# One kernel, two layers: a gated scan and a ternary product; its opening reordered for four x tiles at a time

## The chip, the cores and the metric

The kernel runs on one core of one Trainium2 chip. The metric is device time in microseconds for one execution, from the first to the last instruction of the program and what lies around it. Engines are called TensorE (PE in the profile, PEld for its weight loads), VectorE (DVE), ScalarE (ACT), GpSimd (POOL) and SyncE (SP). SyncE computes nothing and issues DMAs.

## The reference

x is 2 x 8192 x 512 in float32. The program has two parts, each with a layer norm ahead of it and behind it, and a residual sum.

```
n = layernorm(x)
z = sigmoid(n @ W_z + b_z);  h~ = n @ W_h + b_h          # W_z = [W_zf | W_zs], W_h = [W_hf | W_hs], 512 x 512
h[t] = (1 - z[t]) * h[t-1] + z[t] * h~[t]                # scan over the 8192 steps of a sequence
y = sigmoid(h @ W_g + b_g) * h
t = x + layernorm(y)
xh = layernorm(t) @ Hadamard(512)
q = clip(round(xh / s), -8, 7) * s,   s = max|xh| of the row / 7
w = ternary(weight),  scale = mean|weight| of the row
out = t + layernorm(q @ w.T)
```

The biases are not zero: b_z has values near 2 and -2, the others are small.

## The kernel before

**Tiles.** x is cut into 128 tiles of 128 rows by 512 (N = 128). Four tiles, of one sequence, make a group; groups of the two sequences take turns. Tiles are called k, and a step of eight tiles (`BODY`) has two groups. A ring in SBUF (`x_ring`) holds 32 tiles; a load brings one group (1 MB).

**Slots.** Each engine runs its own program over slots s. `run` calls `ahead(s)` and then `slot(s)`; slots -5 to 23 are written out, the rest of the middle is a loop over eight slots, and the end is written out again. The offsets at the top of the file say which tile an operation takes in slot s: x norm and its halves take tile s + 4 (`XN`, `XH`, `XL`), x statistics s + 6 (`XS`), the gate s - 4 (`G`), the second part of the program s - 9 to s - 14. The order of an engine's work is thus written by hand, and the engines meet at semaphores. One DMA queue is fed by SyncE and another by ScalarE.

**Products.** A float32 product is made of three float16 products: the operand is split in a high and a low half (`x_hi`, `x_lo`), and the weights too (`hi_half`, `lo_half`). For each s TensorE makes twelve matmuls of 128x512 for z (`z_product`, bank Z), twelve for h~ (`h_product`, bank H) and, from s = 4 on, twelve for the gate (`gate_product`, bank G). These are called z(s), h(s) and gate(s - 4) below. All go through the helper `three`, line 951. The product z(s) works on four tiles at once, transposed: s takes one block of 128 output columns out of a group's 512 time steps. So z(0) to z(3) need tiles 0 to 3, and z(4) needs tiles 4 to 7.

**Way of an x tile.** `x_stats` (VectorE, L831), `bn_aggr` in `batch` (VectorE, L801), the chain `rstds` (GpSimd, L387 to L398; a power is at L389), `norm_x` (ScalarE, L527, from the ring into a PSUM bank), `x_hi` (ScalarE, L586), `x_lo` (VectorE, L849), and `x_transposed` (a DMA transpose from SyncE, L289). Each transpose waits for the one before it.

**Way of the weights.** They land in `raw_w`, which lies in the buffer of y. For W_z and W_h each: squares (ScalarE, L468, one piece of 128x2048), column norms by a product with ones (TensorE `norm`, L894), a power-of-two scale for each column (VectorE `powers`, L666 and L668), the scaling (VectorE `scale`, L674, four blocks), the high half (ScalarE `hi_half`, L472, one piece), the low half (VectorE `lo_half`, L680, one piece), and the scale row turned to a column (TensorE `column`, L901). For W_h the square of b_h is added to the norm. All this is spread over `ahead(-4)` to `ahead(0)` in between x tiles 0 to 3. W_g is treated alike in `ahead(0)` to `ahead(4)`, multiplied first by the row scales (L726) and then by the column scales (L674). The ternary weights are made in `ahead(5)` to `ahead(9)`.

**Loads.** SyncE issues group 0 of x, then waits for W_h before it issues group 1. ScalarE issues W_z, W_h, biases, W_g and the Hadamard block.

Of the kernel before, what the change touches and what calls it, by code (L numbers as in the profile page):

```python
# [19 lines left out]
F32 = mybir.dt.float32  # L20
# [3 lines left out]
ACT = mybir.ActivationFunctionType  # L24
# [28 lines left out]
STATS0 = -LX  # L53


def sandwich(nc, x, W_zf, b_zf, W_hf, b_hf, W_zs, b_zs, W_hs, b_hs, W_g, b_g, weight, had, out):
# [5 lines left out]
    FIRST, LOOP0 = -LX, 24  # L62
# [15 lines left out]
    def in_batch(s):  # L78

        return not isinstance(s, int) or s < N - LF  # L80
# [23 lines left out]
    with ExitStack() as ctx:  # L104
# [35 lines left out]
        lt = sb("less_than", [P, D], F32)  # L140
# [18 lines left out]

        st = sb("bn_stats", [P, 4, 6], F32)  # L160
# [35 lines left out]
        squares = sem("squares")  # L196
# [55 lines left out]
        def _(sp):  # L252
# [26 lines left out]
            def x_transposed(k, kj):  # L279
# [3 lines left out]
                if after(k, 1):  # L283
                    sp.wait_ge(xT_in, k * 16)
# [3 lines left out]
                src = xs[:, kj % 2, :, :].rearrange("p h d -> p (h d)")  # L288
# [22 lines left out]
            def slot(s):  # L311
                if active(s + QD):
                    levels_transposed(s + QD)
                if active(s + XD):
# [9 lines left out]

            def first_loads(s):

                if s == FIRST:
                    load(0, 0)
                    sp.wait_ge(got_h, 32)
                    load(0, 1)  # L330
                if s in range(-3, 7, 2) or s == 9:
                    step, c = (1 + (s + 3) // 4, (s + 3) % 4 // 2) if s < 7 else (held - 1, B - 1)
                    if (step, c) == (1, 0):
                        sp.wait_ge(got_g, 16)
# [4 lines left out]

            for s in range(FIRST, LAST + 1):  # L340
                first_loads(s)
                slot(s)
# [5 lines left out]
        def _(gp):  # L348
# [5 lines left out]
            chain = 5  # L354

# [90 lines left out]
        def _(act):  # L446
            def halves(dst, first, second, done):

                for n, w in enumerate((first, second)):
                    act.dma_start(dst[:, :, n * D // 2:(n + 1) * D // 2],  # L450
                                  w.rearrange("(k p) n -> p k n", p=P)).then_inc(done, 16)

            halves(raw_w[:, :, 0:D], W_zf, W_zs, got_z)
            halves(raw_w[:, :, D:2 * D], W_hf, W_hs, got_h)
# [18 lines left out]

            def ahead(s):
                if s == -4:
                    act.wait_ge(got_z, 32)
                    square(0, raw_w[:, :, 0:D], sq_z)
                if s == -3:
                    act.wait_ge(got_h, 32)
                    square(1, raw_w[:, :, D:2 * D], sq_h)  # L480
                    hi_half(0, raw_w[:, :, 0:D], wz_hi)
                if s == -2:
                    hi_half(1, raw_w[:, :, D:2 * D], wh_hi)
                if s == 0:
                    act.wait_ge(cols, 1)
                if s == 1:
                    act.dma_start(raw_f, weight.rearrange("(k p) n -> p k n", p=P)).then_inc(got_f, 16)
                    act.wait_ge(cols, 3)
                    square(2, raw_g[:, :, :], sq_g)
                if s == 3:  # L490
                    hi_half(2, raw_g[:, :, :], wg_hi)
# [594 lines left out]
```

## Time and profile before

| | |
|---|---|
| timed, median of 3 runs | 1338.23 us (1338.2 to 1339.14) |
| profiled execution, its own time | 1340.56 us |
| its span | 1338.6 us |
| TensorE busy | 1251.0 us, 93% |
| VectorE busy | 1148.6 us, 86% |
| ScalarE busy | 1038.7 us, 78% |
| GpSimd busy | 1042.3 us, 78% |
| first x product | at 41.46 us |

"Busy" is the time in which an engine executes an instruction. "Idle before" is the time that an engine spent waiting ahead of an instruction; an arrow names what ended the wait. The granted clock is the share of full speed that TensorE had in a stretch: 1.00 is 2.4 GHz, 0.50 is 1.2 GHz. Times in the timeline are counted from the start of the span.

### The profile page before, as it was taken

To read this page: it belongs to the slowest core of one execution; us is meant where nothing else is said; L and a number is where in the kernel's file an instruction comes from. 1 tells how busy PE (TensorE), PEld (TensorE's weight loads), DVE (VectorE), ACT (ScalarE), POOL (GpSimd) and SP (SyncE) were. 2 spreads that over 40 slices of the span, in tenths; PEclk is the share of its full clock that TensorE was granted. 3 is DMA by queue.
4 is the path that set the end of the run, shared out by engine and by line. 5 is a ranking of instruction groups with operands and counts; after the bars stand their busy time and mean duration, and the time that the engine had idled before them with its cause. 6 is when DMAs were issued, how large, how long until landed. Compare 5 with 4: busy or idle time off the path is not lost. (4 is left out here: it accounts for less than half of the span.)

```text
span 1338.6 us, 27055 instructions
## 1 busy us (share of the span) xinstructions
PE 1251.0 (93%) x6621; PEld 633.8 (47%) x6741; DVE 1148.6 (86%) x2655; ACT 1038.7 (78%) x1822; POOL 1042.3 (78%) x2166
## 2 busy tenths in 40 slices
PE   1789999999999999999999999999999999999853
PEld 0335554555555555555555555554545454545431
DVE  4686899999999999999999999999999999887763
ACT  4445888888888888888888888888888888887763
POOL 2313788888888888888888888888888888888664
PEclk9989999999999999999999999999999999999997
DMA  7622345655544455555544555555445554443221
GB/s 214 166 63 63 73 94 136 121 139 119 140 117 107 119 138 119 136 121 134 122 109 117 131 125 130 127 128 129 114 109 125 129 125 98 94 107 64 68 62 57
DMA packets 368410, 153.51 MB, mean 115 GB/s; under 512 B 332124, under 2 KB 334568, under 8 KB 368360
## 3 DMA queue, kind: packets, MB, share of 16 engines
q1 hardware_dynamic: 364736, 148.43, 47.9%
q10 hardware_dynamic: 3624, 4.53, 1.1%
q8 instruction: 17, 0.28, 0.1%
q14 instruction: 33, 0.27, 0.1%
HBM read 38.08 MB, written 33.55 MB: 54 GB/s over the span
## 5 line engine op out<-in xcount | busy, mean ns | idle before, releaser
L951 PE MATMUL bankZ<-xT,wz_hi 128*128 128x512 f16 x1024 | 308.1, 383 | 19.7 <-DMA xT<-x_split 19.7
L951 PE MATMUL bankH<-xT,wh_hi 128*128 128x512 f16 x1024 | 304.6, 379 | 0.0
L518 ACT ACTIVATE bankG<-bankG,raw_biases,inverse_scales 128x512 f32<-128x512 f32 x128 | 96.2, 752 | 149.6 <-PE bankG L951 149.6
L951 PE MATMUL bankG<-h_hi,wg_hi 128*128 128x512 f16 x512 | 194.6, 380 | 3.6 <-DVE h_lo L758 2.6
L951 PE MATMUL bankZ<-xT,wz_lo 128*128 128x512 f16 x512 | 195.6, 382 | 0.0
L951 PE MATMUL bankG<-h_lo,wg_hi 128*128 128x512 f16 x512 | 194.8, 380 | 0.0
L951 PE MATMUL bankG<-h_hi,wg_lo 128*128 128x512 f16 x512 | 194.8, 380 | 0.0
L951 PE MATMUL bankH<-xT,wh_lo 128*128 128x512 f16 x512 | 194.0, 379 | 0.0
L424 POOL TENSOR_SCALAR q<-q_plus_magic 128x512 bf16<-128x512 f32 x128 | 191.7, 1498 | 0.0
L559 ACT ACTIVATE q_plus_magic<-bankK,magic,q_inverse 128x512 f32<-128x512 f32 x128 | 99.6, 778 | 74.8 <-DVE q_inverse L817 74.8
L951 PEld LDWEIGHTS bankH<-xT,wh_hi 128*128 128x128 f16 x1024 | 100.3, 98 | 121.1 <-issue 0.5
L843 DVE TENSOR_TENSOR_SCAN h_scaled<-one_minus_z,h_scaled,bankH 128x512 f32<-128x512 f32 x120 | 152.2, 1268 | 0.6
L389 POOL TENSOR_TENSOR rsqrt<-var_eps,minus_half 128x4 f32<-128x4 f32 (+2 forms) x147 | 140.3, 954 | 11.5
L951 PEld LDWEIGHTS bankZ<-xT,wz_hi 128*128 128x128 f16 x1024 | 100.7, 98 | 101.7 <-issue 17.3
L767 DVE SCALAR_TENSOR_TENSOR bankF<-bankF,w_row 128x512 f32<-128x512 f32 x128 | 89.4, 698 | 61.6 <-PE bankF L967 61.6
L967 PE MATMUL bankF<-ternary,qT 128*128 128x512 bf16 x393 | 108.6, 387 | 34.7 <-ACT ffn_normed L593 28.2
L806 DVE TENSOR_REDUCE absmax<-bankK 128x1 f32<-128x512 f32 x128 | 88.5, 692 | 32.8 <-PE bankK L1021 17.3
L836 DVE SCALAR_TENSOR_TENSOR bankH<-bankH,h_bias,z 128x512 f32<-128x512 f32 x128 | 96.0, 750 | 17.7 <-PE bankH L951 17.5
L387 POOL TENSOR_TENSOR var_eps<-mean_var,eps 128x4 f32<-128x4 f32 (+2 forms) x147 | 29.6, 201 | 104.3 <-DVE mean_var L801 82.1
L545 ACT ACTIVATE z<-bankZ,z_bias,z_scale 128x512 f32<-128x512 f32 x128 | 99.5, 777 | 12.2 <-PE bankZ L951 12.2
L568 ACT ACTIVATE tn<-x_ring,minus_mean_rstd,rstd 128x512 f32 (+1 forms) x128 | 103.8, 811 | 0.4 <-POOL minus_mean_rstd L398 0.4
L593 ACT ACTIVATE ffn_normed<-bankF,minus_mean_rstd,rstd 128x512 f32<-128x512 f32 x128 | 98.6, 771 | 5.7 <-POOL minus_mean_rstd L398 4.9
(148 smaller groups left out, 3014.8 us busy)
## 6 DMA issues: line engine op xcount, KB each, us to landing
x_ring<-in_x SPq DMA_DIRECT2D x32, 1024.0 KB, 5.8
out_dram<-x_ring SPq DMA_DIRECT2D x128, 256.0 KB, 2.2
xT<-x_split SPq DMA_TRANSPOSE x128, 3.2
qT<-q SPq DMA_TRANSPOSE x128, 2.4
tT<-t_split SPq DMA_TRANSPOSE x118, 3.1
raw_g<-in_W_g ACTq DMA_DIRECT2D x1, 1024.0 KB, 10.7
x_ring<-in_weight ACTq DMA_DIRECT2D x1, 1024.0 KB, 7.2
y<-in_W_zf ACTq DMA_DIRECT2D x1, 512.0 KB, 6.9
```

What stands on the lines that cost most here:

```text
L389: gp.tensor_tensor(rt[:, cols_], ve[:, cols_], mhalf[:, cols_], ALU.pow).then_inc(pool, 1)
L424: gp.tensor_scalar(q16[:, :], qv[:, :], MAGIC, None, ALU.subtract).then_inc(q_ready, 1)
L518: nc.scalar.activation(pG[:, :], pG[:, :], ACT.Sigmoid, bias=raw_b[:, 2, b:b + 1], scale=inv[:, 2, b:b + 1]).then_inc(gate_ready, 1)
L545: nc.scalar.activation(z_sb[:, :], pZ[:, :], ACT.Sigmoid, bias=z_bias[:, 0, b:b + 1], scale=z_scale[:, 0, b:b + 1]).then_inc(z_ready, 1)
L559: nc.scalar.activation(qv[:, :], pK[:, :], ACT.Identity, bias=magic[:, 0:1], scale=qi[:, kj:kj + 1]).then_inc(qv_ready, 1)
L568: nc.scalar.activation(tn[:, :], x_tile(k), ACT.Identity, bias=nb[:, bj, 2:3], scale=rs[:, bj, 2:3]).then_inc(tn_ready, 1)
L593: nc.scalar.activation(fn[:, :], pF[:, :], ACT.Identity, bias=nb[:, bj, 3:4], scale=rs[:, bj, 3:4]).then_inc(fn_ready, 1)
L767: v.scalar_tensor_tensor(pF[:, :], pF[:, :], 1.0, w_row[:, :], ALU.mult, ALU.mult, accum_out=y_sum[:, 1, :]).then_inc(f_ready, 1)
L836: v.scalar_tensor_tensor(pH[:, :], pH[:, :], h_bias[:, b:b + 1], z_sb[:, :], ALU.add, ALU.mult).then_inc(zh_ready, 1)
L843: v.tensor_tensor_scan(hs[:, c, b, :], a_sb[:, :], pH[:, :], 0.0 if first else hs[:, c, b, D - 1:D], ALU.mult, ALU.add).then_inc(h_ready, 1)
L951: last = nc.tensor.matmul(ps[:, :], *operands[n], start=n == 0, stop=n == 3 * NB - 1)
L967: last = nc.tensor.matmul(pF[:, :], qT[:, p, b * P:(b + 1) * P], tern[:, b, :], start=b == 0, stop=b == NB - 1)
```

## The change

The opening is no longer spread over slots -5 to -1. Each engine has a function `opening()`, run once, and the slots begin at 0.

- **Tiles 0 to 7** get statistics and scales in two batches of four (`first_stats`, `first_batch`, `first_rstds`), in small tiles of their own. Tiles 0 to 3 are normed and split within the opening, tiles 4 and 5 at the end of slot 1 and tiles 6 and 7 at the end of slot 2 (`first_tiles`). They use three PSUM banks, and the halves go to four places (`x_bank`, `x_halves`), so that the four transposes of a group don't wait for each other.
- **Weights** are squared, scaled and split block by block (128x512), each block with a semaphore count of its own. W_h's squares are made by GpSimd. W_g's two scalings become one instruction for each block in slot 3; its squares take the row scale in ScalarE's activation, and its high half is made in slot 4.
- **Loads**: SyncE issues x group 0, W_z, W_h, x group 1, the four transposes, W_g and x group 2, in this order and in one queue. ScalarE keeps the biases, the Hadamard block and, in slot 1, the ternary weights. Within a slot SyncE now issues its transposes ahead of a load.

```diff
-STATS0 = -LX
+OPEN = 8
+STATS0 = OPEN - LX
-    FIRST, LOOP0 = -LX, 24
+    FIRST, LOOP0 = 0, 24
+    def first_tiles(s):
+        return (2 * s + 2, 2 * s + 3) if isinstance(s, int) and 1 <= s <= NB // 2 else ()
+    def opened(k):
+        return isinstance(k, int) and k < OPEN
+        def x_bank(k):
+            return (pA, pK, pG, pA, pA, pK, pA, pK)[k] if opened(k) else pA
+        def x_halves(k, kj):
+            if opened(k):
+                return (xs[:, 0, :, :], xs[:, 1, :, :], ts[:, :, :], tT[:, 0, :, :])[k % NB]
+            return xs[:, kj % 2, :, :]
 # SyncE, x_transposed
-                if after(k, 1):
+                if NB <= k < OPEN:
+                    sp.wait_ge(xT_in, NB * 16)
+                elif k >= OPEN:
                     sp.wait_ge(xT_in, k * 16)
...
+            def opening():
+                load(0, 0)
+                halves(raw_z, W_zf, W_zs, got_z)
+                halves(raw_h, W_hf, W_hs, got_h)
+                load(0, 1)
+                for k in range(NB):
+                    x_transposed(k, k)
+                sp.dma_start(raw_g[:, :, :], W_g.rearrange("(k p) n -> p k n", p=P)).then_inc(got_g, 16)
+                sp.wait_ge(x_in[0], 16)
+                load(1, 0)
             def first_loads(s):
-                if s == FIRST:
-                    load(0, 0)
-                    sp.wait_ge(got_h, 32)
-                    load(0, 1)
...
             for s in range(FIRST, LAST + 1):
-                first_loads(s)
                 slot(s)
+                first_loads(s)
 # GpSimd
+            def first_rstds(n):
+                four = slice(n * NB, (n + 1) * NB)
+                gp.wait_ge(mv_open, n + 1)
+                gp.tensor_tensor(ve0[:, :], mv0[:, four, 1], eps0[:, :], ALU.add).then_inc(pool_open, 1)
...
+                gp.tensor_tensor(rt0[:, :], ve0[:, :], mhalf[:, :], ALU.pow).then_inc(pool_open, 1)
...
+            def opening():
+                first_rstds(0)
+                gp.wait_ge(got_h, 32)
+                for b in range(NB):
+                    gp.tensor_tensor(sq_h[:, b, :], raw_h[:, b, :], raw_h[:, b, :], ALU.mult).then_inc(squares_h, 1)
+                first_rstds(1)
 # ScalarE
+            def opening():
+                act.wait_ge(got_z, 32)
+                for b in range(NB):
+                    nc.scalar.activation(sq_z[:, b, :], raw_z[:, b, :], ACT.Square).then_inc(squares, 1)
+                for k in range(NB):
+                    norm_x(k, k, None, None)
+                    x_hi(k, k)
+                hi_half(0, raw_z, wz_hi)
+                hi_half(1, raw_h, wh_hi)
...
+                    for b in range(NB):
+                        nc.scalar.activation(sq_g[:, b, :], raw_g[:, b, :], ACT.Square, scale=g_rows[:, b:b + 1])\
+                            .then_inc(squares, 1)
-                if s == 3:
+                if s == 4:
                     hi_half(2, raw_g[:, :, :], wg_hi)
 # VectorE
+            def opening():
+                for k in range(NB):
+                    first_stats(k)
+                first_batch(0)
+                ve_.wait_ge(got_brow, 32)
+                link(v.scalar_tensor_tensor(b_row[:, :], b_row[:, :], 2.0, b_row[:, :], ALU.mult, ALU.mult))
+                link(v.tensor_scalar(b_row[:, :], b_row[:, :], TINY, None, ALU.max))
+                ve_.wait_ge(norms, 1)
+                powers(0, rows[:, 0, :], pZ[:, :])
+                for b in range(NB):
+                    if b % 2 == 0:
+                        x_lo(b // 2, b // 2)
+                    scale_block(0, b, raw_z, rows[:, 0, :])
+                for k in (2, 3):
+                    x_lo(k, k)
+                lo_half(0, raw_z, wz_hi, wz_lo)
+                ve_.wait_ge(norms, 2)
+                link(v.scalar_tensor_tensor(rows[:, 1, :], pH[:, :], 2.0 * D, b_row[:, :], ALU.mult, ALU.add))
+                powers(1, rows[:, 1, :], rows[:, 1, :])
+                for b in range(NB):
+                    scale_block(1, b, raw_h, rows[:, 1, :])
+                z_columns()
+                lo_half(1, raw_h, wh_hi, wh_lo)
+                h_columns()
+                for k in range(NB, OPEN):
+                    first_stats(k)
+                first_batch(1)
+                ve_.wait_ge(cols, 2)
...
                 if s == 3:
-                    scale(2, raw_g, rows[:, 0, :])
+                    ve_.wait_ge(scale_row, 3)
+                    for b in range(NB):
+                        v.scalar_tensor_tensor(raw_g[:, b, :], raw_g[:, b, :], g_rows[:, b:b + 1], rows[:, 0, :],
+                                               ALU.mult, ALU.mult).then_inc(scaled, 1)
 # the slots of ScalarE and VectorE end with
+                for k in first_tiles(s):
+                    norm_x(k, k, None, None)       # VectorE: x_lo(k, k)
+                    x_hi(k, k)
 # TensorE
+            def opening():
+                pe.wait_ge(consts, 2)
+                pe.wait_ge(idents, 2)
+                norm(0, pZ, sq_z, squares)
+                column(0, pF, 0)
+                pe.wait_ge(got_b, 80)
+                nc.tensor.transpose(pT[:, 0:P], b_blocks[:, :], ident[:, :]).then_inc(b_ps, 1)
+                norm(1, pH, sq_h, squares_h)
+                column(1, pY, 1)
+                pe.wait_ge(weights, 1)
```

## Rows read from the trace of the kernel before

**Rows 1.** The page, part 1: busy us, share of the span, instructions.
```profile
PE 1251.0 (93%) x6621; PEld 633.8 (47%) x6741; DVE 1148.6 (86%) x2655; ACT 1038.7 (78%) x1822; POOL 1042.3 (78%) x2166
```
**Rows 2.** Windows: length, busy of PE, PEld, DVE, ACT, POOL; clock, DMA, GB/s.
```profile
70.00:71.00 1.00, 0.00 (x0) 0.00 (x0) 0.90 (x3) 0.97 (x2) 0.00 (x0) 0.50 1.04 202
80.00:90.00 10.00, 10.00 (x49) 4.61 (x48) 9.69 (x20) 4.11 (x7) 2.11 (x8) 1.00 0.26 73
700.00:800.00 100.00, 99.47 (x541) 51.00 (x551) 91.00 (x211) 84.17 (x150) 86.00 (x169) 1.00 0.53 127
```
**Rows 3.** Waits of TensorE, 0 to 110 and 80 to 1250 us: total, times, longest.
```profile
PE bankZ L951 <- DMA xT<-x_split: 19.7, 2, 13.6
...
PE bankG L951 <- DVE h_lo L758: 2.6, 1, 2.6
```
**Rows 4.** Timeline, 41 to 80 us: start, duration, instruction, count, idle before.
```profile
41.46 1.01 PE L951 MATMUL bankZ<-xT,wz_hi 128*128 128x512 f16 x2 [13.61 <-DMA xT<-x_split]
...
46.28 0.59 PE L951 MATMUL bankH<-xT,wh_hi 128*128 128x512 f16 x2
...
49.15 0.76 DVE L836 SCALAR_TENSOR_TENSOR bankH<-bankH,h_bias,z 128x512 f32<-128x512 f32 x1 [5.48 <-PE bankH L951]
...
50.02 1.22 DVE L843 TENSOR_TENSOR_SCAN h_scaled<-one_minus_z,bankH 128x512 f32<-128x512 f32 x1
...
51.46 0.59 PE L951 MATMUL bankH<-xT,wh_hi 128*128 128x512 f16 x2
...
71.94 1.03 PE L951 MATMUL bankZ<-xT,wz_hi 128*128 128x512 f16 x2 [6.07 <-DMA xT<-x_split]
...
76.89 0.60 PE L951 MATMUL bankH<-xT,wh_hi 128*128 128x512 f16 x2
...
79.48 0.38 PE L951 MATMUL bankG<-h_hi,wg_hi 128*128 128x512 f16 x1
```
**Rows 5.** Timeline of VectorE and ScalarE, 7 to 27 us.
```profile
7.42 0.69 DVE L831 BATCH_NORM_STATS2 bn_stats<-x_ring 128x6 f32<-128x512 f32 x1
...
9.21 1.91 ACT L468 ACTIVATE h_lo<-y 128x2048 bf16<-128x2048 f32 x1 [3.49 <-DMA y<-in_W_zs]
...
16.91 0.69 DVE L666 TENSOR_SCALAR scale_rows<-bankZ 128x512 int32<-128x512 int32 x1
...
18.09 2.50 DVE L674 TENSOR_TENSOR y<-y,scale_rows 128x512 f32<-128x512 f32 x4
...
25.09 0.67 DVE L698 SCALAR_TENSOR_TENSOR scale_rows<-bankH,q_plus_magic 128x512 f32<-128x512 f32 x1
...
26.72 2.50 DVE L674 TENSOR_TENSOR y<-y,scale_rows 128x512 f32<-128x512 f32 x4
```
**Rows 6.** SyncE's timeline, a window, and landings of the first twelve x transposes.
```profile
0.73 11.86 SPq L260 DMA_DIRECT2D x_ring<-in_x  x2
...
3.00:11.00 8.00, 0.00 (x0) 0.00 (x0) 1.74 (x8) 3.27 (x3) 1.99 (x9) 1.00 1.07 362
...
DMA to landing us min/median/max: 3.1/3.1/9.0
```
**Rows 7.** GpSimd's power, grouped (busy, mean ns, idle), and ScalarE's timeline.
```profile
L389 POOL TENSOR_TENSOR rsqrt<-var_eps,minus_half 128x4 f32<-128x4 f32 x109 | 113.1, 1037 | 8.5
...
31.07 0.76 ACT L527 ACTIVATE bankA<-x_ring,minus_mean_rstd,rstd 128x512 f32<-128x512 f32 x1
...
32.35 0.78 ACT L527 ACTIVATE bankK<-x_ring,minus_mean_rstd,rstd 128x512 f32<-128x512 f32 x1
```
**Rows 8.** GpSimd's 128x256 sum, grouped, and GpSimd and VectorE in the timeline.
```profile
L407 POOL TENSOR_TENSOR butterfly<-tn 128x256 f32<-128x256 f32 x118 | 86.2, 731 | 0.0
...
37.77 2.33 POOL L398 TENSOR_TENSOR minus_mean_rstd<-minus_mean_rstd 128x1 f32<-128x1 f32 x1
...
1262.92 1.50 POOL L424 TENSOR_SCALAR q<-q_plus_magic 128x512 bf16<-128x512 f32 x1
...
1263.39 0.69 DVE L763 TENSOR_TENSOR x_ring<-x_ring,ffn_normed 128x512 f32<-128x512 f32 x1 [0.26 <-ACT ffn_normed L593]
```

More of the change, by code:

```diff
@@ L313, in slot @@
                     levels_transposed(s + QD)
[L314 removed]
+                if active(s + XD) and not opened(s + XD):
                     x_transposed(s + XD, (s + XD) % BODY)
+                for k in first_tiles(s):
+                    x_transposed(k, k)
                 if active(s + TD) and not wide(s + TD):
@@ L323, in slot, with halves @@
                         refill(step, c)
-            def first_loads(s):
-                if s == FIRST:
-                    load(0, 0)
-                    sp.wait_ge(got_h, 32)
-                    load(0, 1)
[L331 to L334, printed above, removed]
+            def halves(dst, first, second, done):
+                for n, w in enumerate((first, second)):
+                    sp.dma_start(dst[:, :, n * D // 2:(n + 1) * D // 2],
+                                 w.rearrange("(k p) n -> p k n", p=P)).then_inc(done, 16)
+            def opening():
[4 more added lines that the diff above has]
+                for k in range(NB):
+                    x_transposed(k, k)
+                sp.dma_start(raw_g[:, :, :], W_g.rearrange("(k p) n -> p k n", p=P)).then_inc(got_g, 16)
+                sp.wait_ge(x_in[0], 16)
+                load(1, 0)
+            def first_loads(s):
+                if s in range(1, 11, 2):
+                    step, c = 1 + (s + 1) // 4, (s + 1) % 4 // 2
                     if (step, c) == (held - 1, B - 1):
@@ L446, in _ @@
         def _(act):
[L447 to L454, printed above, removed]
+            for n, b in enumerate((b_hf, b_hs)):
+                act.dma_start(b_row[:, n * D // 2:(n + 1) * D // 2],
+                              b.rearrange("(a n) -> a n", a=1).broadcast_to([P, D // 2])).then_inc(got_brow, 16)
             act.wait_ge(consts, 1)
@@ L603, in slot @@
             def slot(s, j):
-                if active(s + XN):
+                if active(s + XN) and not opened(s + XN):
                     norm_x(s + XN, (j + XN) % BODY, s + XN - LX, (j + XN - LX) % BODY)
@@ L609, in slot @@
                     ffn_spread(s + FV, j + FV - LF)
-                if active(s + XH):
+                if active(s + XH) and not opened(s + XH):
                     x_hi(s + XH, (j + XH) % BODY)
@@ L864, in slot @@
                     levels_max(s + QM)
-                if active(s + XL):
+                if active(s + XL) and not opened(s + XL):
                     x_lo(s + XL, (j + XL) % BODY)
@@ L873, in slot @@
                     t_lo(s + TL, (j + TL) % BODY)
-                if active(s + XS):
+                if active(s + XS) and not opened(s + XS):
                     x_stats(s + XS, (j + XS) % BODY, s)
@@ L883, in slot @@
                     scan(s + SC, (j + SC) % BODY // NB, (j + SC) % NB)
+                for k in first_tiles(s):
+                    x_lo(k, k)
+            opening()
             run(ve_, slot, ahead)
@@ L889, in _, with norm @@
         def _(pe):
-            def norm(n, ps, sq):
-                pe.wait_ge(squares, n + 1)
+            def norm(n, ps, sq, done):
                 for b in range(NB):
+                    pe.wait_ge(done, (n == 2) * NB + b + 1)
                     last = nc.tensor.matmul(ps[:, :], ones16[:, :], sq[:, b, :], start=b == 0, stop=b == NB - 1)
@@ L909, in ahead @@
             def ahead(s):
[L910 to L923 removed]
                 if s == 2:
[L925 removed]
+                    norm(2, pG, sq_g, squares)
                 if s == 3:
```

187 lines of the change are left out of this document (87 added, 100 removed).

## The prediction, made blind

> **What bounds the kernel now.** The page's busy shares come first: TensorE is busy 1251.0 of 1338.6 us [rows 1]. Then the windows: it is full from 80 us on, 10.00 of 10 us from 80 to 90 and 99.47 of 100 from 700 to 800, where VectorE has 91.00 [rows 2]. So nothing that happens beside TensorE after 80 us shortens the run, and each us by which the same TensorE work starts earlier is a us off the end. Next TensorE's waits [rows 3]: up to 110 us the z products wait twice for transposes, 19.7 us together; from 80 to 1250 us there is one wait of 2.6 us. Last, the timeline, which shows the two places where time is lost [rows 4]: the first z product starts at 41.46 us, and that of slot 4, z(4), at 71.94 after 6.07 us of idling. In that idling the granted clock fell to 0.50, the 1.2 GHz level [rows 2], so z(4) takes 76.89 - 71.94 = 4.95 us, where the twelve products of h(4) right behind it take 79.48 - 76.89 = 2.6 at full clock.
>
> The cause of the first is the order on VectorE and ScalarE: weights and x tiles share one chain of slots, each x tile waits for statistics of its own, z(0) needs four tiles, and ScalarE and the low halves work on the weights in pieces of 128x2048 [rows 5].
>
> **Loads.** Before, x group 0 is read at 7.42, W_z at 9.21 [rows 5], and W_h is in at 12.2, where SyncE, which waits for it, issues its second load (both are issued by 0.73 + 11.86 = 12.6, the second in 0.4) [rows 6]. That is 3.15 MB and the bias rows' 0.26; at the 362 GB/s of 3 to 11 us [rows 6] it is 9.4 us, so the stream began at 2.8. In one queue x is first: 1.05 + 0.26 MB, 3.6 us: x at 6.4. As many bytes lie ahead of the end of W_z and of W_h as before: 9.3 and 12.2. x group 1 is in at 15.1. Issued at 12.2 before, it held the first transpose back, 9.0 us from issue to landing, where the median is 3.1 [rows 6]; now the first transpose is issued at 14, nearly behind it. W_g goes behind the first four transposes.
>
> **Part 1, up to z(0).** Statistics four at 0.65 and the aggregates 0.5: 9.5. GpSimd's chain of five steps has 1.04 in the power of four columns [rows 7], the other steps put at 0.25 each: 11.5. ScalarE: four squares for one piece of 1.91 [rows 5], 0.1 more for each of the three cuts, from 9.3 to 11.5; then an x pair (norm, high half) every 1.28 (31.07 to 32.35) [rows 7]: x_hi(0) done at 13.0, x_hi(3) at 17.0, and the four W_z high halves at 0.5 by 19.1. TensorE has the z norm at 12.1. From there on VectorE is the chain:
> - powers of W_z: 18.09 - 16.91 = 1.2 [rows 5]
> - four scale blocks and four x_lo, at 2.50 / 4 = 0.62 each [rows 5]: 5.0
> - four W_z low halves at 0.62: 2.5
> - W_h's row: 26.72 - 25.09 = 1.6 [rows 5]
> - its four transposes, which stand ahead of z(0) on TensorE: 1.1
>
> 12.1 + 1.2 + 5.0 + 2.5 + 1.6 + 1.1 = 23.5, against 41.46: 18.0 earlier. The x pairs on ScalarE keep ahead of the x_lo. The fourth x_lo is done at 18.3, its transpose is issued by 19.0 and lands at 22.1: covered by 1.4 us.
>
> **GpSimd's squares of W_h.** No row shows its 128x512 product. From two sides: two 128x256 sums at 0.73 are 1.5, and the narrowing of 128x512 takes 1.50 [rows 8], so four from 12.2 end at 18.2 undisturbed. But an operation on one column that GpSimd began with W_h's low halves on VectorE (two SBUF operands) stood 2.33 us, as long as these [rows 8]. The scale blocks and low halves are of that kind. If it slips in behind single ones, the squares end at about 19.5; if it waits out both pairs of scale blocks and all low halves, at 22.3. VectorE asks for the norm at 20.8, and TensorE adds 0.5. So they cost 0 to 2.0; nearer to neither, I take 1.0.
>
> The other way round, VectorE's sum at 1263.39, with two SBUF operands, began inside GpSimd's narrowing of 1.50 us (from 1262.92) and took 0.69, no more than W_h's scale blocks do [rows 8, 5]. So VectorE is charged nothing.
> "SBUF — State Buffer" of the Trainium skill, section "Who interferes with whom", says otherwise: whichever of the two starts first has the shared ports for its whole instruction, and the other fully blocks. The trace agrees where VectorE was first and not where GpSimd was. By the rule VectorE's chain would pay for the squares as well, which is rival 2.
>
> **Part 2, z(0) to h(1).** z(0) at the low clock is 46.28 - 41.46 = 4.8 [rows 4]: 28.3. Beside it VectorE scales W_h 2.5 (25.0), sets z's columns 0.8, W_h's low halves 2.5 (28.3, just in time for h(0)), h's columns 0.8, and then the second four statistics and aggregates, 3.0: 32.1. Only then does it take h(0), ready at 30.9; product and scan are 0.8 and 1.2 [rows 4]. h(1) starts at 34.1, against 51.46: 17.4 earlier. 0.6 are given back to the statistics that stand ahead of slot 0.
>
> **Part 3, h(1) to gate(0).** Tiles 4 to 7 go in pairs behind slots 1 and 2. VectorE, when h(1) ends (36.7): z\*h and scan 2.0 (38.9), x_lo of 4 and 5 1.2, W_g's powers 1.2, the low half of h and the statistics of tile 8 1.2 (42.6); h(2) is there at 42.9; z\*h and scan 2.0 (45.0), x_lo of 6 and 7 1.2: 46.2. Transpose 7 is issued at 46.9 and lands at 50.0. h(3) ends at 48.5, so 1.5 of the 6.07 us of idling are left: z(4) at 50.0, against 71.94: 21.9 earlier. SyncE's load of slot 1 (1 MB) is moved between transposes 5 and 6; issued at 41.6 it is over by 47.5, ahead of transpose 7. The granted clock was down by 70 us, four us into the idling [rows 2]; after 1.5 us I expect it up, so that z(4) takes 2.6 and not 4.95.
> Next late is VectorE. W_g takes one fused pass (four at 0.7) where it took two in slots 0 and 3, but it lies in slot 3: 2.8, then aggregate, low half, statistics 1.5, z\*h and scan 2.0, to 52.4; then W_g's low halves 2.6 and aggregate, x_lo(8), h's low half 1.5: 56.4. TensorE is ready for the first gate product at 50.0 + 5.2 = 55.2 and waits 1.2: gate(0) at 56.5, against 79.48: 23.0 earlier.
>
> **Part 4, after.** VectorE stands to TensorE as before, the program of the slots is the same, and TensorE is full [rows 2]: nothing more is won or lost. Table load, biases and identity lie under the loads. SyncE has transposes ahead of loads within a slot now; where TensorE doesn't wait for them [rows 3] that is worth nothing.
>
> **Sum.** 18.0 (z(0)) - 0.6 + 4.5 (z(4)) + 2.3 (clock) - 1.2 (gate) = 23.0, less 1.0 for the held squares: 22.0. The profiled execution took 1340.56 us with a span of 1338.6 and would take 1318.6. The median of the timed runs, 1338.23, is 2.3 lower: **1316.2 us**.
>
> **Rivals.**
> 1. *The transposes bind.* Four at a time have no row; before, one behind 1 MB took 9.0 us [rows 6]. If the fourth does (19.0 + 9.0), z(0) is at 28.0, 4.5 later, all of it kept: 1320.7. Against it: the load ahead is over at 15.
> 2. *GpSimd holds VectorE too.* Four squares of 1.5 in turn with four scale blocks put the last x_lo at 22.3 in place of 18.3. The chain is 4.0 later, but the squares then no longer bind (1.0 back): 1319.2. For it: the rule; against it: the sum at 1263.39, though the narrowing reads one operand and a square two.
> 3. *Given back in slots 4 to 9.* VectorE has 9.69 busy in 80-90 [rows 2]; with less slack it can't feed TensorE, and half of what part 3 wins (5.6) comes back as waits: 1319.
> 4. *Slower.* The loop settles at another offset of GpSimd against VectorE, in which an operation held as in [rows 8] makes TensorE wait in each slot. Some 100 slots follow slot 24; from 0.22 us a slot (of 1251.0 / 128 = 9.8) the 22 us are used up, 0.3 makes 1346. Against it: VectorE has 9 us in 100 to spare [rows 2].
> 5. *It doesn't do what it says.* x isn't ahead of the weights and is read at 7.4 as before: the pairs start 1 us later, under the powers; 1317.
>
> **Chances.** Forecast 0.55 (1313.5 to 1318.5), rival 1 0.12, rival 2 0.14, rival 3 0.12, rival 4 0.02, rival 5 and the rest 0.05. The range, 1312 to 1322.5: below, all squares in time, no wait at the gate, z(0) another 2 us earlier; above, rival 1 or 2 and 2 to 3 us of small waits. 0.2% is 2.7 us, about what a measurement of this kernel can tell. Faster 0.97, same 0.01, slower 0.02: only rival 4 costs as much as was won.
>
> **What would show it.** x statistics from 6.4; z(0) at 23.5 to 25.5; h(1) at 34 to 36; z(4) at 50 to 52, the granted clock 1.00 there; gate(0) at 56.5 to 58.5; of the squares some over 2 us. It is wrong if z(0) is later than 27, if z(4) waits over 4 us with the clock at 0.50, or if TensorE's windows after 80 us are under 9.9 of 10.

## The result, and the profile after

The changed kernel takes 1322.95 us (median of four runs, 1322.33 to 1324.23), the kernel before beside it 1338.68 (1338.2 to 1339.56). The ratio is 0.988, with an interval of 0.9867 to 0.9892: 15.7 us faster. The profiled execution took 1323.57 us with a span of 1321.8; it is to be held against 1340.56 and 1338.6, so by the profiles the gain is 17.0, by the spans 16.8. The sum had said 22.0. The sign was right, the size was not, and the time is 0.45 us above the range's upper end.

The markers of the timeline tell where. The forecast's column is the prediction's, in which 1.0 us for held squares was taken off only in the sum.

| Start of, us | before | forecast | after |
|---|---|---|---|
| statistics of x (x has landed) | 7.42 | 6.4 | 8.88 |
| W_z's squares (W_z has landed) | 9.21 | 9.3 | 13.62 |
| powers of W_z's norms | 16.91 | 12.1 | 16.58 |
| W_h's row | 25.09 | 20.8 | 26.42 |
| z(0), first z product | 41.46 | 23.5 | 28.99 |
| h(1) | 51.46 | 34.1 | 38.99 |
| z(4) | 71.94 | 50.0 | 55.27 |
| h(4) | 76.89 | 52.6 | 57.87 |
| gate(0) | 79.48 | 56.5 | 60.89 |

z(0) is 12.5 us earlier, z(4) 16.7, h(4) 19.0, gate(0) 18.6. By the start of VectorE's scans, the lead is then between 18.4 and 18.6 in all slots from 4 to 28, and 17.0 at slot 118. So there are two questions: why z(0) is 5.5 us later than forecast, and what takes 1.6 us between slot 28 and slot 118, where TensorE is as full as before.

The page of the changed kernel, parts 1 and 3. The first line answers [rows 1]; the second is the queue that brings instructions (packets, MB, share), which had 33 packets and 0.27 MB before.

```profile
PE 1250.3 (95%) x6621; PEld 632.1 (48%) x6741; DVE 1142.5 (86%) x2647; ACT 1039.9 (79%) x1836; POOL 1030.8 (78%) x2116
...
q14 instruction: 87, 0.71, 0.2%
```

TensorE's busy time is that of before to 0.7 us: all that was won is idle time. Windows of the changed kernel, with the columns of [rows 2], and the wait for transposes [rows 3]:

```profile
3.00:4.00 1.00, 0.00 (x0) 0.00 (x0) 0.00 (x0) 0.17 (x1) 0.00 (x0) 1.00 0.49 114
...
3.00:11.00 8.00, 0.00 (x0) 0.00 (x0) 2.12 (x4) 0.17 (x1) 0.00 (x0) 1.00 0.89 287
50.00:60.00 10.00, 8.15 (x38) 3.54 (x37) 9.90 (x21) 7.58 (x12) 2.33 (x9) 1.00 0.86 241
...
80.00:90.00 10.00, 10.00 (x54) 5.26 (x52) 7.09 (x15) 6.62 (x12) 3.89 (x16) 1.00 0.42 132
700.00:800.00 100.00, 99.42 (x539) 50.81 (x549) 91.40 (x213) 84.43 (x150) 86.89 (x170) 1.00 0.54 125
```
```profile
PE bankZ L1031 <- DMA xT<-tT: 1.9, 1, 1.9
```

The idling ahead of z(4) is down from 6.07 to 1.9 us and the granted clock stays at 1.00 in 50 to 60. From 80 us on the windows look like those of before. From 3 to 11 us, however, 287 GB/s come in, where [rows 6] has 362.

Timeline of the changed kernel's opening on VectorE, ScalarE and GpSimd, which answers [rows 5]:

```profile
8.88 2.47 DVE L761 BATCH_NORM_STATS2 first_stats<-x_ring 128x6 f32<-128x512 f32 x4 [7.06 <-DMA x_ring<-in_x]
...
13.62 2.19 ACT L696 ACTIVATE h_lo<-y 128x512 bf16<-128x512 f32 x4 [10.45 <-DMA y<-in_W_zs]
...
16.58 0.69 DVE L741 TENSOR_SCALAR scale_rows<-bankZ 128x512 int32<-128x512 int32 x1 [3.77 <-PE bankZ L988]
17.30 0.65 DVE L743 TENSOR_SCALAR scale_rows<-scale_rows 128x512 int32<-128x512 int32 x1
...
16.64 5.11 POOL L420 TENSOR_TENSOR h_lo<-y 128x512 bf16<-128x512 f32 x4 [2.36 <-DMA y<-in_W_hs]
...
18.48 2.37 DVE L748 TENSOR_TENSOR y<-y,scale_rows 128x512 f32<-128x512 f32 x2
...
21.37 1.52 DVE L748 TENSOR_TENSOR y<-y,scale_rows 128x512 f32<-128x512 f32 x2
...
24.02 2.48 DVE L753 TENSOR_TENSOR wz_lo<-y,wz_hi 128x512 f16<-128x512 f32 x4
...
26.42 0.68 DVE L805 SCALAR_TENSOR_TENSOR scale_rows<-bankH,q_plus_magic 128x512 f32<-128x512 f32 x1
```

Two things are to be seen. Each load lands late: 8.88 for 6.4, 13.62 for 9.3, 16.64 for 12.2. And GpSimd's four squares end at 21.75, long before VectorE wants the norm at 26.42, so nobody waits for them; but VectorE's pair of scale blocks that lies beside them takes 2.37 us, the next 1.52, where [rows 5] has 2.50 for four, and the second operation of the powers takes 0.65 where it took 0.43.

TensorE's timeline, which answers [rows 4]:

```profile
28.99 1.06 PE L1031 MATMUL bankZ<-xT,wz_hi 128*128 128x512 f16 x2
...
38.99 0.60 PE L1031 MATMUL bankH<-xT,wh_hi 128*128 128x512 f16 x2
...
55.27 0.60 PE L1031 MATMUL bankZ<-xT,wz_hi 128*128 128x512 f16 x2 [1.85 <-DMA xT<-tT]
...
57.87 0.59 PE L1031 MATMUL bankH<-xT,wh_hi 128*128 128x512 f16 x2
...
60.89 0.39 PE L1031 MATMUL bankG<-h_hi,wg_hi 128*128 128x512 f16 x1 [0.27 <-DVE h_lo L851]
```

z(4) takes 57.87 - 55.27 = 2.6 us, as forecast, where it took 4.95.

In the kernel before, VectorE waited for the bias rows too:

```profile
15.72 0.69 DVE L690 SCALAR_TENSOR_TENSOR q_plus_magic<-q_plus_magic 128x512 f32<-128x512 f32 x1 [1.96 <-DMA q_plus_magic<-in_b_hs]
```

They were issued at 6.98 and 7.38 and came only at 15.7, just ahead of the powers at 16.91.

### The profile page after: what moved, and what is told of

The parts are those of the page before. It is cut to its first block and busy times, and to the rows that moved or that the text cites. A ratio compares the mean times of both kernels' runs of the same rounds, so it can differ in the third digit from the quotient of the medians.

```text
span 1321.8 us, 26992 instructions
## 1 busy us (share of the span) xinstructions
PE 1250.3 (95%) x6621; PEld 632.1 (48%) x6741; DVE 1142.5 (86%) x2647; ACT 1039.9 (79%) x1836; POOL 1030.8 (78%) x2116
## 5 line engine op out<-in xcount | busy, mean ns | idle before, releaser
L458 POOL TENSOR_TENSOR rsqrt<-var_eps,minus_half 128x4 f32<-128x4 f32 (+3 forms) x139 | 135.9, 978 | 10.9
L638 ACT ACTIVATE squares_out<-bankF,mean_var 128x512 bf16<-128x512 f32 x128 | 86.6, 676 | 27.2 <-POOL mean_var L427 26.4
```

The costliest lines, as they stand in the source:

```text
L458: gp.tensor_tensor(rt[:, cols_], ve[:, cols_], mhalf[:, cols_], ALU.pow).then_inc(pool, 1)
```

## The experiments

Each kernel was timed in three to five rounds beside the kernel before, four executions of each variant and ten of e6; the medians of the kernel before were 1339.09 (beside e1 to e4) and 1339.28 (beside e6 to e9). Span, markers, "loop" and q14 come from one profiled execution of each. "Ratio" is against the kernel before beside it. The medians of most variants lie within 2 us of each other while single runs of one of them spread by up to 6, so what they settle they settle by markers of the traces. The spread comes in part from the end of the run: after 1225 us TensorE waits now and then, and the granted clock falls to 0.50 in other places each time. For that reason the column "loop" reads the loss between slots 28 and 118 alone: the time from scan 28 to scan 118, less what it is in the kernel before (856.49 us).

| Kernel | median (range) | ratio (interval) | span | x | powers | z(0) | gate(0) | loop | q14 |
|---|---|---|---|---|---|---|---|---|---|
| before | 1338.68 | 1 | 1338.6 | 7.42 | 16.91 | 41.46 | 79.48 | 0 | 33 |
| after | 1322.95 (1322.33 to 1324.23) | 0.988 (0.9867 to 0.9892) | 1321.8 | 8.88 | 16.58 | 28.99 | 60.89 | 1.59 | 87 |
| e1 | 1324.4 (1321.2 to 1326.03) | 0.989 (0.9872 to 0.9908) | 1319.4 | 6.24 | 16.14 | 28.33 | 60.42 | 1.63 | 87 |
| e2 | 1323.2 (1321.66 to 1326.23) | 0.9873 (0.9855 to 0.9891) | 1324.4 | 8.92 | 16.23 | 28.44 | 61.77 | 1.89 | 87 |
| e3 | 1322.22 (1320.28 to 1323.04) | 0.9865 (0.9847 to 0.9882) | 1321.2 | 9.20 | 16.80 | 27.82 | 59.73 | 2.3 | 87 |
| e4 | 1322.15 (1320.25 to 1325.15) | 0.9872 (0.9849 to 0.9895) | 1320.3 | 8.84 | 16.58 | 29.0 | 61.23 | 0.01 | 33 |
| e6 | 1343.14 (1341.47 to 1347.2) | 1.0027 (1.0015 to 1.0038) | 1345.4 | 7.54 | 18.45 | 42.71 | 79.45 | 3.69 | 88 |
| e7 | 1321.91 (1320.24 to 1322.41) | 0.9864 (0.9848 to 0.9881) | 1319.8 | 6.51 | 12.66 | 27.03 | 58.94 | 3.32 | 87 |
| e8 | 1318.62 (1317.21 to 1321.43) | 0.9849 (0.983 to 0.9868) | 1315.4 | 6.52 | 12.56 | 25.86 | 57.77 | 0.01 | 33 |
| e9 | 1330.71 (1330.13 to 1332.18) | 0.9931 (0.9914 to 0.9947) | 1330.3 | 8.95 | 16.16 | 30.86 | 67.67 | 2.45 | 87 |

### e1: the bias rows behind the others

Theory A for the late loads: the two loads that spread half a bias row each (1 KB) over 128 partitions, at 0.73 us the first on ScalarE's queue, slow the whole stream. Rival B: one queue for x and weights is slower than two.

```diff
 # ScalarE
-            for n, b in enumerate((b_hf, b_hs)):
-                act.dma_start(b_row[:, n * D // 2:(n + 1) * D // 2],
-                              b.rearrange("(a n) -> a n", a=1).broadcast_to([P, D // 2])).then_inc(got_brow, 16)
...
+            act.wait_ge(x_in[0], 16)
+            for n, b in enumerate((b_hf, b_hs)):
+                act.dma_start(b_row[:, n * D // 2:(n + 1) * D // 2],
+                              b.rearrange("(a n) -> a n", a=1).broadcast_to([P, D // 2])).then_inc(got_brow, 16)
```

> The changed kernel, but ScalarE issues the two broadcast loads of the bias row behind all its other loads and only when x group 0 is in; they stood first. After the change x was read at 8.88 us, W_z squared from 13.62, and 2 to 5 us moved 50 to 200 GB/s. Theory A (the bias rows at the head slow the start of the stream): the full rate is there some 2 us earlier, x at 6.7, W_z at 11.5, z(0) at 26.9 instead of 28.99, the time about 2 us less, 1321. Rival B (it is the single queue that is slow to start and to signal): x at 8.3 to 8.9, z(0) within 0.5 of 28.99, 1323.

Windows and VectorE's timeline of e1:

```profile
3.00:4.00 1.00, 0.00 (x0) 0.00 (x0) 0.00 (x0) 0.00 (x0) 0.00 (x0) 1.00 1.03 393
...
3.00:11.00 8.00, 0.41 (x1) 0.10 (x1) 2.85 (x8) 1.19 (x3) 1.55 (x5) 1.00 1.07 362
```
```profile
14.96 0.69 DVE L794 SCALAR_TENSOR_TENSOR q_plus_magic<-q_plus_magic 128x512 f32<-128x512 f32 x1 [5.83 <-DMA q_plus_magic<-in_b_hs]
...
16.14 0.69 DVE L742 TENSOR_SCALAR scale_rows<-bankZ 128x512 int32<-128x512 int32 x1
```

The stream is back at the 362 GB/s of before, x is in at 6.24 (forecast 6.4) and W_z's squares begin at 9.81 (9.3). So the bias rows at the head are what made x and W_z late. W_h is another matter: GpSimd's squares, which wait for it, begin at 15.77, only 0.9 us earlier; e7 comes back to that. Of theory A's 2 us almost nothing arrives (z(0) at 28.33, not 26.9), because VectorE now waits 5.83 us for those rows: its two operations on them stand ahead of the powers, which start at 16.14 for 16.58. The median isn't lower than that of the changed kernel.

### e2: the weights on a queue of their own

```diff
 # SyncE
                 load(0, 0)
-                halves(raw_z, W_zf, W_zs, got_z)
-                halves(raw_h, W_hf, W_hs, got_h)
+                sp.wait_ge(got_h, 32)
                 load(0, 1)
 # ScalarE, behind the bias rows
+            for dst, pair, done in ((raw_z, (W_zf, W_zs), got_z), (raw_h, (W_hf, W_hs), got_h)):
+                for n, w in enumerate(pair):
+                    act.dma_start(dst[:, :, n * D // 2:(n + 1) * D // 2],
+                                  w.rearrange("(k p) n -> p k n", p=P)).then_inc(done, 16)
```

> The changed kernel, but ScalarE's queue loads W_z and W_h (behind the two bias rows), and SyncE loads x group 1 when W_h is in, as before the change. Rival B (the single queue): x at 7.4 and W_z at 9.2 to 9.5 as before, z(0) at 24.7, 1319. Theory A (the bias rows): both come 2 us later than before the change, x at 9.5, W_z at 11.3, z(0) at 26.7, 1321.

Windows of e2:

```profile
3.00:4.00 1.00, 0.00 (x0) 0.00 (x0) 0.00 (x0) 0.00 (x0) 0.00 (x0) 1.00 1.14 115
...
3.00:11.00 8.00, 0.00 (x0) 0.00 (x0) 2.08 (x4) 1.49 (x2) 0.00 (x0) 1.00 1.01 275
```

x at 8.92, squares at 13.27, 275 GB/s: as late as in the changed kernel, and W_z 2 us later than theory A had it. B falls. In the slow us from 3 to 4 the DMA engines move 115 GB/s, where they move 393 without the bias rows (e1). What holds them isn't shown: their busy share in that us is 1.14 here, 0.49 in the changed kernel and 0.18 in e3 (with 59 GB/s).

### e3: GpSimd writes a constant in place of W_h's squares

The column norms of W_h are left out. The question is whether GpSimd's squares hold VectorE (rival 2) or cost nothing.

```diff
-                    gp.tensor_tensor(sq_h[:, b, :], raw_h[:, b, :], raw_h[:, b, :], ALU.mult).then_inc(squares_h, 1)
+                    gp.memset(sq_h[:, b, :], 0.01).then_inc(squares_h, 1)
```

> The changed kernel, but in place of W_h's squares GpSimd writes a constant there (left out: the column norms of W_h), which reads nothing from SBUF. In the changed kernel two scale blocks took 2.37 us and the next two 1.52, where 1.24 is the undisturbed pair, and a 0.43 us operation took 0.65. Theory C (GpSimd's squares, reading two operands, hold VectorE): all blocks take 0.62, the column transposes and z(0) come 1.6 us earlier, at 27.4; time 1321.3. Rival D (VectorE is slowed by something else, such as the loads landing in the same rows): the blocks take as long as now, z(0) at 28.9, 1323.

VectorE's timeline of e3:

```profile
17.53 0.60 DVE L743 TENSOR_SCALAR scale_rows<-scale_rows 128x512 int32<-128x512 int32 x1
...
18.65 1.28 DVE L748 TENSOR_TENSOR y<-y,scale_rows 128x512 f32<-128x512 f32 x2
...
20.45 1.28 DVE L748 TENSOR_TENSOR y<-y,scale_rows 128x512 f32<-128x512 f32 x2
```

Both pairs take 1.28, where the changed kernel has 2.37 and 1.52. From the powers to z(0) it is 27.82 - 16.80 = 11.02 us, in the changed kernel 28.99 - 16.58 = 12.41: VectorE was held for 1.4 us. That is clear of the scatter: where the squares are as in the changed kernel and nothing else in this stretch differs, it is 12.42 in e4, 12.21 in e2 and 12.19 in e1. C holds, z(0) at 27.82 for its 27.4. The second operation of the powers, with one operand, is stretched by the constant's writing too (0.60 for 0.43), so 1.4 is a little less than the whole hold: by the stretches of the changed kernel it is 1.09 + 0.24 + 0.22 = 1.6. The squares are held in turn: the first, beside an operation that reads a PSUM bank, took 1.04 us, the two that met scale blocks 1.49 and 1.48. gate(0) is 1.2 earlier; the median is only 0.7 lower, as this execution loses 0.7 more in the loop.

### e4 and e6: where the loop of VectorE's instructions lies

The lead shrinks within the loop of 12 turns of eight slots. VectorE's timeline there, first in the changed kernel:

```profile
388.59 0.70 DVE L860 SCALAR_TENSOR_TENSOR bankF<-bankF,w_row 128x512 f32<-128x512 f32 x1 [1.62 <-issue]
```

and the same instruction of the same turn in the kernel before:

```profile
405.75 0.70 DVE L767 SCALAR_TENSOR_TENSOR bankF<-bankF,w_row 128x512 f32<-128x512 f32 x1 [0.42 <-PE bankF L967]
```

"issue" is time in which the engine waited for nothing that the profile shows. With the 87 packets of the instruction queue this makes theory E: the changed program is shorter ahead of the loop (539 instructions of VectorE in place of 567; in the trace scan 24 is VectorE's instruction 604 in place of 632), the loop's start lies elsewhere in what is fetched, and at each jump back instructions have to be fetched again. "Runtime: NRT & Kernel Launch" of the Trainium skill, section "Instruction fetch mechanics", has the mechanism: fetching ahead is sequential, and a jump to instructions that are no longer held stands until they have come. It gives 256 instructions for 16 KiB; an estimate from that is 64 bytes each. A packet of the instruction queue here is 0.71 MB / 87 = 8.2 KB, by that estimate 128 instructions. The rival: VectorE's and GpSimd's work meets otherwise in the loop since the opening has changed (rival 4's place).

e4 puts 28 writes of one column, which cost nothing to TensorE's schedule, into slots 12 to 15, ahead of the loop, so that it starts at instruction 567 again. e6 puts 100 of them (into a tile that is free there) ahead of the loop of the kernel before: 667, which is 539 + 128.

```diff
 # e4, VectorE of the changed kernel; e6 the same in the kernel before, ten in each of slots 12 to 21
+                if s in (12, 13, 14, 15):
+                    for n in range(7):
+                        v.memset(spare[:, (s - 12) * 7 + n:(s - 12) * 7 + n + 1], 0.0)
```

> The changed kernel with 28 one-column memsets more on VectorE, in slots 12 to 15 (0.06 us each, where VectorE is busy 6 to 7 of 10 us), so that its loop starts as far into its program as before the change (instruction 567 for 539). After slot 28 the changed kernel loses 1.6 us against the kernel before, 0.13 at each turn of the loop, VectorE stands 1.6 us at each turn without a wait, and the instruction queue has 87 packets for 33. Theory E (where the loop lies in VectorE's program decides what has to be fetched again at each turn): the packets go back to 35 to 45, the drift is gone, 1321.4. Rival F (the drift comes from the engines' offsets against each other, from the shorter opening): drift and packets as in the changed kernel, 1323.

> The kernel before the change with 100 one-column memsets more on VectorE in slots 12 to 21 (0.06 us each, where TensorE is full and VectorE has room), which puts the start of its loop at instruction 667 instead of 567: 128 further than the changed kernel's 539, and 128 instructions of 64 bytes are the 8192 bytes of a packet of the instruction queue. Theory E (a place in steps of 8192 bytes decides): the kernel before now shows what the changed one does, about 87 packets on the instruction queue, VectorE standing 1.6 us at each turn, 1.6 us lost from slot 28 to 118, 1340. Rival (it is the shorter program or the new opening): packets stay at about 33, time 1338.5, plus what the memsets cost.

VectorE's timeline and the instruction queue of e4, then of e6:

```profile
387.52 0.70 DVE L864 SCALAR_TENSOR_TENSOR bankF<-bankF,w_row 128x512 f32<-128x512 f32 x1 [0.41 <-PE bankF L1051]
...
q14 instruction: 33, 0.27, 0.1%
```
```profile
407.14 0.70 DVE L770 SCALAR_TENSOR_TENSOR bankF<-bankF,w_row 128x512 f32<-128x512 f32 x1 [1.65 <-issue]
...
q14 instruction: 88, 0.72, 0.2%
```

In the changed kernel VectorE stands for 1.3 to 1.6 us ahead of this instruction at each of the 11 jumps back (at some the profile puts the wait down to TensorE); in the kernel before it waits 0.42 at most there. In e4 the standing is gone, the packets are 33 again, and the loop loses 0.01 us. In e6 both are there in a kernel that has nothing of the change: its scan 28 starts at 299.36 (299.39 without the writes), and from there to scan 118 it loses 3.69 us, more than twice what was expected; the median is 1343.14 for 1340, and the ratio, 1.0027, has an interval that lies above 1. That is E, shown both ways, and the rival falls. The table agrees: the three kernels with 33 packets (before, e4, e8) lose 0.01 us at most, the seven with 87 or 88 lose 1.59 to 3.69. That the place counts in steps of 128 instructions rests on these three starts (539 and 667 bad, 567 good) and isn't tested further. In e4 the median gained 0.8, less than the spread of its runs; its span gained 1.5.

### e7: the bias rows late, and used late

e1 with VectorE's two operations on the rows moved behind W_z's low halves.

```diff
 # VectorE, beside e1's edit
                 first_batch(0)
-                ve_.wait_ge(got_brow, 32)
-                link(v.scalar_tensor_tensor(b_row[:, :], b_row[:, :], 2.0, b_row[:, :], ALU.mult, ALU.mult))
-                link(v.tensor_scalar(b_row[:, :], b_row[:, :], TINY, None, ALU.max))
                 ve_.wait_ge(norms, 1)
...
                 lo_half(0, raw_z, wz_hi, wz_lo)
+                ve_.wait_ge(got_brow, 32)
+                link(v.scalar_tensor_tensor(b_row[:, :], b_row[:, :], 2.0, b_row[:, :], ALU.mult, ALU.mult))
+                link(v.tensor_scalar(b_row[:, :], b_row[:, :], TINY, None, ALU.max))
                 ve_.wait_ge(norms, 2)
```

> The changed kernel with the bias rows loaded behind x group 0, as in e1_bias_late, and VectorE's two operations on them moved behind W_z's low halves. In e1 x was read at 6.24 and W_z squared from 9.81, 2.6 and 3.8 us earlier than after the change, but VectorE then waited 5.83 us for the bias rows, and z(0) gained only 0.7. Theory A: with that wait gone powers start at 12.7, z(0) follows 12.4 later less the 0.4 and 0.7 of overlap that change little, at 24.8 to 25.3, and the whole run is 3.7 to 4.2 us shorter than the changed one, 1319. Rival B (z(0) is bound by the transposes or by W_h's squares, which start at 15.8 with W_h): z(0) no earlier than 27.5.

VectorE and GpSimd in the timeline of e7:

```profile
16.13 2.13 DVE L749 TENSOR_TENSOR y<-y,scale_rows 128x512 f32<-128x512 f32 x2
...
16.46 5.15 POOL L420 TENSOR_TENSOR h_lo<-y 128x512 bf16<-128x512 f32 x4 [5.02 <-DMA y<-in_W_hs]
...
19.38 3.97 DVE L754 TENSOR_TENSOR wz_lo<-y,wz_hi 128x512 f16<-128x512 f32 x4
```

The powers start at 12.66, 3.9 us earlier and 0.6 from the forecast's 12.1. z(0) comes only 2.0 earlier, at 27.03, which is neither theory A's 24.8 to 25.3 nor B's 27.5. Of the 3.9 us, VectorE's bias operations, now in the chain, take 1.2. The rest goes to GpSimd: W_h still lands at 16.46, the squares now lie beside a scale block (the pair takes 2.13 for 1.28) and W_z's low halves (3.97 for 2.50), and the stretches add up to 2.3 us in place of 1.6. An earlier chain met the same squares in a worse place. Of the 2.0 us the loop takes back 1.7 (3.32 for 1.59), and the median is 1.0 lower.

Why W_h is no earlier can be read from the windows, e7 first, then the changed kernel:

```profile
12.00:13.00 1.00, 0.62 (x2) 0.10 (x1) 0.34 (x1) 0.97 (x2) 0.00 (x0) 1.00 0.48 147
```
```profile
12.00:13.00 1.00, 0.00 (x0) 0.00 (x0) 0.78 (x2) 0.00 (x0) 0.92 (x2) 1.00 1.10 349
```

The slow stretch hasn't gone, it has moved. Issued at 6.4 us, the bias rows now travel between W_z and W_h: W_h's squares start 6.7 us after W_z's, in the changed kernel 3.0. The same dip is in e1 (175 GB/s from 11 to 12) and in the kernel before (135 from 12 to 13), each time while these rows were under way. It isn't shown alone: x group 1, which shares W_h's queue, was also issued earlier in e7 (4.2 for 7.3), and no run puts the rows behind W_h.

### e8: bias rows late, W_h's squares on ScalarE, and the 28 writes

e7, with W_h's squares on ScalarE, behind the four x pairs and ahead of W_z's high halves, and e4's 28 writes.

```diff
 # GpSimd
-                gp.wait_ge(got_h, 32)
-                for b in range(NB):
-                    gp.tensor_tensor(sq_h[:, b, :], raw_h[:, b, :], raw_h[:, b, :], ALU.mult).then_inc(squares_h, 1)
 # ScalarE
+                act.wait_ge(got_h, 32)
+                for b in range(NB):
+                    nc.scalar.activation(sq_h[:, b, :], raw_h[:, b, :], ACT.Square).then_inc(squares_h, 1)
                 hi_half(0, raw_z, wz_hi)
```

> All that the runs point to, in one: bias rows late as in e7, W_h's squares on ScalarE between the x pairs and W_z's high halves instead of on GpSimd, and the 28 memsets of e4. If the costs add, z(0) is at 24.3 to 24.8 (GpSimd's hold of 1.4 us gone, 0.6 to 0.9 of it paid back on ScalarE), 4.4 us ahead of the changed kernel, the loop's drift of 1.6 is gone, and the run takes 1317.0. If GpSimd's hold is only replaced by ScalarE being late, z(0) is at 25.3 or later and the run takes 1318 or more.

VectorE's timeline of e8:

```profile
16.03 1.28 DVE L750 TENSOR_TENSOR y<-y,scale_rows 128x512 f32<-128x512 f32 x2
...
19.69 2.50 DVE L755 TENSOR_TENSOR wz_lo<-y,wz_hi 128x512 f16<-128x512 f32 x4 [1.18 <-ACT wz_hi L529]
```

Nothing on VectorE is stretched any more, but it waits 1.18 for ScalarE, which has the squares now, and z(0) starts at 25.86. So the costs don't add: it is the second case of the expectation, the hold in part replaced by ScalarE being late. The median is 1318.62, 4.3 under the changed kernel's. Of the span's 6.4 us, 3.1 are there at gate(0), 1.6 come from the loop, and the rest lies behind slot 118, where executions differ. It is the fastest of all that ran, and still 2.4 us above the forecast's 1316.2.

### e9: one transpose at a time

This asks what the change's free transposes are worth (rival 1's field): each x transpose waits for the one before, as it did before.

```diff
-                if NB <= k < OPEN:
-                    sp.wait_ge(xT_in, NB * 16)
-                elif k >= OPEN:
+                if k >= 1:
                     sp.wait_ge(xT_in, k * 16)
```

> The changed kernel with each x transpose waiting for the one before it, as before the change (the four places for the halves stay). Theory G (free transposes are part of the gain): transpose 3, now issued at 24.8, waits for transpose 2 (23.5 + 3.2) and lands at 29.9, so z(0) is 0.9 later than 28.99, and z(4), which waited 1.85 for transpose 7, is 2 later; the run 2 us longer, 1325. Rival H (the queue carries one transpose at a time anyway): nothing changes, 1323.

TensorE and SyncE in the timeline of e9, and its windows:

```profile
50.66 0.57 SPq L290 DMA_DIRECT2D x_ring<-in_x  x1
51.87 1.24 SPq L319 DMA_TRANSPOSE xT<-t_split  x1
57.62 1.23 SPq L319 DMA_TRANSPOSE xT<-tT  x1
...
60.73 1.03 PE L1029 MATMUL bankZ<-xT,wz_hi 128*128 128x512 f16 x2 [6.36 <-DMA xT<-tT]
...
65.08 0.59 PE L1029 MATMUL bankH<-xT,wh_hi 128*128 128x512 f16 x2
```
```profile
50.00:60.00 10.00, 4.37 (x21) 1.76 (x18) 9.90 (x19) 5.29 (x9) 2.14 (x8) 0.87 0.73 178
60.00:70.00 10.00, 9.27 (x35) 3.86 (x36) 4.48 (x10) 2.56 (x4) 2.34 (x8) 0.78 0.50 133
```

The time is 7.8 us above the changed kernel's, far more than expected; 6.8 of it are there at gate(0). z(0) is 1.9 later; then the transpose issued at 51.87, behind 1 MB for x, keeps the next from being issued until 57.62, TensorE idles for 6.36 us ahead of z(4), the granted clock falls as it did before, and z(4) takes 65.08 - 60.73 = 4.35 for 2.6. So half of the change's gain hangs on the four transposes of a group not waiting for each other, above all on those of tiles 4 to 7.

## Why the prediction was right and wrong

The forecast was 5.0 us off by the profiled executions (22.0 for 1340.56 - 1323.57 = 17.0). Of these 3.4 are there at gate(0) (22.0 for 18.6) and 1.6 arise in the loop.

- **Loads: the step that failed.** It took the 362 GB/s of 3 to 11 us for the new order too and counted bytes only. But those 8 us were measured in a kernel that issues the bias rows at 6.98, behind both weights; the change issues them at 0.73, at the head. Moved bytes weren't the cost: the same 0.26 MB, early, hold the rate at 114 GB/s in 3 to 4 us and 287 in 3 to 11. That puts W_z 4.3 us later and the powers 4.5 (16.58 for 12.1). Shown by e1, with e2 against the rival; in e7, without the rows at the head, the powers are at 12.66, so 3.9 of the 4.5 are theirs and 0.6 have no cause shown. W_h, forecast at 12.2, came at 16.64, and neither e1 nor e7 brought it back. Rival 5 had x at 7.4 for another reason, and a price of 1; it neither named this nor sized it.
- **From the powers to W_h's row.** Forecast 8.7, measured 26.42 - 16.58 = 9.8. Undisturbed it would be 8.4 by the 1.4 us of e3 (there it is 25.26 - 16.80 = 8.46), so the plain sum was right to 0.3, and the held operations are the miss. "So VectorE is charged nothing" was wrong, and with it who pays for the interference: the squares were to be held by VectorE, at 1.0. They were (1.04 to 1.49 us each), but no one waited for them; they also held VectorE, and that cost the chain 1.4. The row from which I argued had GpSimd reading one operand; a square reads two. I had seen that difference in rival 2 and gave it 0.14. The rule of "SBUF — State Buffer" of the Trainium skill, section "Who interferes with whom", by which the one that starts first keeps the other out, agrees with e3, e7 and e8 and doesn't with that row: in the trace of the kernel before, 15 such sums begin inside a narrowing, and each takes 0.67 to 0.69 us. Rival 2 had the right mechanism at the wrong price: 4.0, where it is 1.4 to 1.6 here and 2.3 in e7, since only some of the squares meet VectorE's operations with two SBUF operands; the low halves of x take one of theirs from PSUM and keep their 0.68 us.
- **From the row to z(0).** 2.6 for 2.7. z(0) was ended by the row's transposes, not by x's: rival 1 falls.
- **z(0) to h(1).** 0.6 were to be given back to the statistics ahead of slot 0; nothing was (12.5 and 12.5).
- **z(4).** Gained against h(1): 4.2 for 4.5. The clock: 2.35 for 2.3, as forecast, and e9 shows that it hangs on that idling, for there it fell again.
- **gate(0).** It waits 0.27, not 1.2: 0.4 given back. Part 3's estimate of VectorE was 0.8 too dear. Rival 3 falls with it: TensorE is full from 80 to 90.
- **Part 4, "nothing more is won or lost".** Wrong by 1.6 us. Rival 4 had looked for a loss that recurs in the loop and had it per slot and from GpSimd; it recurs per turn, 0.13 us each, and hangs on where the loop's instructions lie (e4, e6).

From z(0) on, the sum of the misses is: loads 4.5, chain 1.1, row -0.1, statistics -0.6, z(4) 0.3, gate -0.8, and the 1.0 for the squares, which was charged and didn't arise: 3.4. With the loop's 1.6 it is the 5.0.

What stays open: what makes the stream slow while 1 KB is spread over 128 partitions, as the engines' busy share in the slow us differs from run to run; what W_h would gain with these rows behind it; why only 0.13 to 0.31 us of VectorE's standing at each turn reach TensorE, and why the sum differs between kernels with the same packets (1.59 in the changed kernel, 3.32 in e7, 3.69 in e6); and how the last 90 us would run with equal gaps.

## What to carry to other kernels

A rate measured over a stretch of loads belongs to their order: before it is used for a new order, ask which loads move to the head, and keep small loads that are spread over partitions behind all of the ones that the chain waits for, with their users as late as they; moved only part of the way, they seem to slow the next load instead (W_h in e7). When a chain on VectorE is made shorter or moved, look at what GpSimd does beside it with two operands, and price it by an overlap of exactly that kind. And in a kernel with a loop, look at the packets of the instruction queue and at "issue" gaps at its turns: adding or removing code anywhere ahead of it can switch a small cost on or off.

## What the runs showed of the hardware

- Two loads that spread 1 KB each over 128 partitions (128 KB each as written), issued first, leave 59 to 115 GB/s in the us from 3 to 4 (393 without them) and 268 to 287 GB/s in the 8 us from 3 to 11 (362 without them). Issued at 6.4 us, they leave 147 GB/s from 12 to 13 (e7), where the changed kernel has 349.
- Four products of two operands of 128x512 take GpSimd 5.1 us beside VectorE, 1.04 to 1.49 each. While they run, VectorE's operations with two SBUF operands stretch: a pair from 1.28 to 2.37 us, four from 2.50 to 3.97; one with a single operand went from 0.43 to 0.65. Under a narrowing with one operand 15 of them took 0.67 to 0.69.
- The same loop brings 33 or 87 packets of 8.2 KB on the instruction queue, by where it starts, and with 87 or 88 VectorE stands for 1.3 to 1.9 us at each jump back.
- With up to four transposes in flight and no wait between them TensorE waited once, for 1.9 us, ahead of z(4); one at a time, the same kernel took 7.8 us more.
